# Graph network, value pass: one spread product per chunk, turn and spread ahead of the sums, scatters dealt anew

### What does this kernel compute?

```python
mx = segment_max(scores, dst)                  # the "top" of each node and head
ex = exp(scores - mx[dst])
den = maximum(segment_sum(ex, dst), 1e-08)
out = segment_sum(v[src] * (ex / den[dst])[:, :, None], dst)   # 16 features a head
x = layer_norm(x + out.reshape(N, 128) @ oW + ob)
```

### Which lines change?

The three bf16 parts of a tile's tops now lie side by side (24 columns), so one product of 24 columns a chunk replaces three accumulating ones of 8; VectorE adds the three parts up with a reduction. TensorE's body becomes turn(j+1), spread(j), total(j-2), where it was turn(j), total(j-2), spread(j). VectorE's body begins with the reduction for step j+1, and its register loads for the adds stand after the weighting of the step before. The two memsets and the splitting of the tops move from blocks of their own into the pass. The value pass issues 465 scatters instead of 494; the feed-forward issues 12 at its start and the output projection 34 instead of 24; the last layer norm issues what is left. `stage`, the ring of four and ScalarE's body are as they were.

```diff
@@ -1276,7 +1276,7 @@
     s_oh, s_rows = sem(tag + "_one_hot"), [sem(f"{tag}_rows{k}") for k in range(2)]
     s_tr, s_trc, s_ex = sem(tag + "_turned"), sem(tag + "_turned_copied"), sem(tag + "_spread")
     s_d, s_p, s_wr = sem(tag + "_differences"), sem(tag + "_weights"), sem(tag + "_weighted")
-    s_sum, s_acc = sem(tag + "_summed"), sem(tag + "_added")
+    s_sum, s_acc, s_parts = sem(tag + "_summed"), sem(tag + "_added"), sem(tag + "_parts_made")
     W = D + heads + NREL
     span = heads
     with ExitStack() as ctx:
@@ -1286,23 +1286,11 @@
         hot = sb("_hot", [P, RING, U, P])
         hot_t = ctx.enter_context(nc.sbuf_tensor(tag + "_hot_t", [P, 2, U, P], BF16))
 
-        parts = ctx.enter_context(nc.sbuf_tensor(tag + "_parts", [P, 3, NT, span], BF16))
-        rest = sb("_rest", [P, NT, span])
+        parts = ctx.enter_context(nc.sbuf_tensor(tag + "_parts", [P, NT, 3 * span], BF16))
+        rest, tops = sb("_rest", [P, NT, span]), sb("_tops", [P, U, heads])
         diff = sb("_diff", [P, 2, U, heads])
         rows = sb("_rows", [P, 2, U, D])
         weighted = sb("_weighted", [P, 2, U, W])
-        with nc.Block() as block:
-            @block.vector
-            def _(dve):
-                dve.memset(m.sums_odd[:, :, 0:W], 0.0)
-                left = m.top[:, :, 0:span]
-                for part in range(3):
-                    dve.tensor_copy(parts[:, part, :, :], left)
-                    dve.drain()
-                    if part < 2:
-                        dve.tensor_tensor(rest[:, :, :], left, parts[:, part, :, :], ALU.subtract)
-                        dve.drain()
-                        left = rest[:, :, :]
         with nc.Block() as block:
             @block.sync
             def _(sp):
@@ -1326,22 +1314,27 @@
                                          weighted[:, k, u, :], start=True, stop=True)
                     last.then_inc(s_sum, 1)
 
+                def turn(j, s):
+                    pe.wait_ge(s_oh, j + 1)
+                    for u in range(U):
+                        last = pe.transpose(m.ps_t[:, s % 2, u * P:(u + 1) * P], hot[:, s, u, :], m.ident[:, :])
+                    last.then_inc(s_tr, 1)
+
                 def body(j, s, i):
                     k = s % 2
-                    pe.wait_ge(s_oh, j + 1)
-                    for u in range(U):
-                        last = pe.transpose(m.ps_t[:, k, u * P:(u + 1) * P], hot[:, s, u, :], m.ident[:, :])
-                    last.then_inc(s_tr, 1)
-                    if began(j - 2):
-                        total(j - 2, (s + 2) % RING)
+                    if within(j + 1):
+                        turn(j + 1, (s + 1) % RING)
                     tiles = tiles_of_chunks(nc, m, ENG.PE, j)
                     pe.wait_ge(s_trc, j + 1)
                     after(pe, s_d, j - 1)
                     for u in range(U):
-                        for part in range(3):
-                            last = pe.matmul(m.ps_k[:, k, u * span:(u + 1) * span], hot_t[:, k, u, :],
-                                             parts[:, part, bass.ds(tiles[u], 1), :], start=(part == 0), stop=(part == 2))
+                        last = pe.matmul(m.ps_k[:, k, u * 3 * span:(u + 1) * 3 * span], hot_t[:, k, u, :],
+                                         parts[:, bass.ds(tiles[u], 1), :], start=True, stop=True)
                     last.then_inc(s_ex, 1)
+                    if began(j - 2):
+                        total(j - 2, (s + 2) % RING)
+                turn(0, 0)
+                pe.wait_ge(s_parts, 1)
                 in_rounds(NG, RING, body)
                 total(NG - 2, RING - 2)
                 total(NG - 1, RING - 1)
@@ -1373,14 +1366,11 @@
 
             @block.vector
             def _(dve):
-                def add(j, k):
-                    tiles = tiles_of_chunks(nc, m, ENG.DVE, j)
-                    dve.wait_ge(s_sum, j + 1)
-                    for u in range(U):
-                        a = (m.acc, m.sums_odd)[u % 2][:, bass.ds(tiles[u], 1), 0:W]
-                        dve.tensor_tensor(a, a, m.ps_o[:, k, u // 2, (u % 2) * W:(u % 2 + 1) * W].unsqueeze(1), ALU.add)
-                        if u % 2 == 1 and u < U - 1:
-                            dve.drain()
+                held = {}
+
+                def add(k, u):
+                    a = (m.acc, m.sums_odd)[u % 2][:, bass.ds(held["tiles"][u], 1), 0:W]
+                    dve.tensor_tensor(a, a, m.ps_o[:, k, u // 2, (u % 2) * W:(u % 2 + 1) * W].unsqueeze(1), ALU.add)
 
                 def weigh(j, s, i):
                     k = s % 2
@@ -1392,31 +1382,62 @@
                                       weighted[:, k, :, D:D + heads].unsqueeze(3).broadcast_to([P, U, heads, D // heads]),
                                       ALU.mult)
 
-                def differences(j, s):
-
-                    k = s % 2
+                def spread_tops(j, k):
                     dve.wait_ge(s_ex, j + 1)
-                    spread = m.ps_k[:, k, 0:U * span].rearrange("p (u h) -> p u h", u=U)
-                    dve.tensor_tensor(diff[:, k, :, :], m.R[:, cols(j), R_BIAS:R_BIAS + heads], spread[:, :, 0:heads],
-                                      ALU.subtract)
+                    dve.tensor_reduce(tops[:, :, :], m.ps_k[:, k, 0:U * 3 * span].rearrange("p (u k h) -> p u h k", u=U, k=3),
+                                      AX, ALU.add)
+
+                def differences(j, k):
+                    dve.tensor_tensor(diff[:, k, :, :], m.R[:, cols(j), R_BIAS:R_BIAS + heads], tops[:, :, :], ALU.subtract)
 
                 def body(j, s, i):
-                    if began(j - 2):
-                        add(j - 2, s % 2)
+                    k, adding = s % 2, began(j - 2)
+                    if within(j + 1):
+                        spread_tops(j + 1, 1 - k)
+                    if adding:
+                        dve.wait_ge(s_sum, j - 1)
+                        add(k, 0)
+                        add(k, 1)
+                    dve.drain()
+                    if adding:
+                        add(k, 2)
+                        add(k, 3)
+                    if within(j + 1):
+                        differences(j + 1, 1 - k)
                     weigh(j, s, i)
-                    if within(j + 1):
-                        differences(j + 1, (s + 1) % RING)
+                    if began(j - 1):
+                        held["tiles"] = tiles_of_chunks(nc, m, ENG.DVE, j - 1)
                     dve.drain().then_inc(s_wr, 1)
                     if within(j + 1):
                         dve.sem_inc(s_d, 1)
-                    if began(j - 2):
+                    if adding:
                         dve.sem_inc(s_acc, 1)
 
+                left = m.top[:, :, 0:span]
+                for part in range(3):
+                    to = parts[:, :, part * span:(part + 1) * span]
+                    dve.tensor_copy(to, left)
+                    dve.drain()
+                    if part < 2:
+                        dve.tensor_tensor(rest[:, :, :], left, to, ALU.subtract)
+                        dve.drain()
+                        left = rest[:, :, :]
+                dve.sem_inc(s_parts, 1)
+                dve.memset(m.acc[:, :, :], 0.0)
+                dve.memset(m.sums_odd[:, :, 0:W], 0.0)
+                spread_tops(0, 0)
+                dve.drain()
                 differences(0, 0)
                 dve.drain().then_inc(s_d, 1)
                 in_rounds(NG, RING, body)
                 for j in (NG - 2, NG - 1):
-                    add(j, j % 2)
+                    if j == NG - 1:
+                        held["tiles"] = tiles_of_chunks(nc, m, ENG.DVE, j)
+                    dve.wait_ge(s_sum, j + 1)
+                    for u in range(U):
+                        if u == 2:
+                            dve.drain()
+                        add(j % 2, u)
                     dve.drain()
                 dve.tensor_tensor(m.acc[:, :, 0:W], m.acc[:, :, 0:W], m.sums_odd[:, :, 0:W], ALU.add)
 
@@ -1614,6 +1635,7 @@
 
             @block.gpsimd
             def _(pool):
+                scatter_edges(m, pool, 12)
                 for i in range(NT // B):
                     apart(pool, s_var, i + 1)
                     pool.tensor_tensor(rstd[:, :], var[:, :], m.minus_half[:, 0:var.shape[1]], ALU.pow).then_inc(s_rstd, 1)
@@ -1700,12 +1722,7 @@
             dve.memset(m.top[:, :, :], -BIG)
     score_pass(nc, sem, m, "a0", m.table_vq, 2 * D, H0)
     settle_scatter(nc, m, A, sem)
-
-    with nc.Block() as block:
-        @block.vector
-        def _(dve):
-            dve.memset(m.acc[:, :, :], 0.0)
-    value_pass(nc, sem, m, "v0", H0, 494)
+    value_pass(nc, sem, m, "v0", H0, 465)
 
 
     s_deg = sem("degrees")
@@ -1737,7 +1754,7 @@
         dve.drain()
         dve.tensor_tensor(rows, rows, m.b_o[:, :].unsqueeze(1).broadcast_to([P, rows.shape[1], D]), ALU.add)
 
-    project_rows(nc, sem, m, "oproj", normalised, m.w_o[:, :], residual, scatter=24)
```

(1 more changed line is left out.)

### What did one profiled run look like?

One profiled execution on the slowest core, in us unless ns is written; L12 is line 12 of the kernel. 1 busy time (PEld: TensorE's weight loads), 2 busy tenths in 40 slices (PEclk: granted clock), 3 DMA queues, 4 the chain that ended last, 5 costly groups with the idle time before them and its releaser, 6 DMA issues. The chain is left out here.

```text
span 9165.5 us, 154803 instructions
## 1 busy us (share of the span) xinstructions
PE 6679.7 (73%) x40123; PEld 5105.5 (56%) x40123; DVE 5067.4 (55%) x17600; ACT 3077.1 (34%) x8262; POOL 4398.4 (48%) x4441
## 2 busy tenths in 40 slices
PE   6437767699461999999999946677367776577775
PEld 5136766577340555556565635555355554277775
DVE  5557777566645444444443356666655555544444
ACT  1024454488330000000000036666266664033332
POOL 1567777477775000000000047777177775077775
PEclk9656676799775999999999955555555555866565
DMA  3468888433100555555555512222322223211113
GB/s 107 85 162 280 281 282 277 107 87 86 32 1 21 183 189 182 185 183 189 181 185 182 182 40 53 53 54 54 38 54 53 54 53 45 115 53 52 52 52 49
DMA packets 584727, 1047.90 MB, mean 114 GB/s; under 512 B 168420, under 2 KB 413524, under 8 KB 549074
## 3 DMA queue, kind: packets, MB, share of 16 engines
q1 hardware_dynamic: 397602, 742.43, 25.0%
q0 software_dynamic: 155168, 284.37, 12.6%
q10 hardware_dynamic: 31248, 13.00, 0.8%
HBM read 851.64 MB, written 187.79 MB: 113 GB/s over the span
## 5 line engine op out<-in xcount | busy, mean ns | idle before, releaser
L1804 PE MATMUL ps_o<-hop_parts,hop_adj 128*128 128x384 bf16 x12985 | 2164.4, 327 | 225.3 <-DVEq L1838 225.3
L1804 PEld LDWEIGHTS ps_o<-hop_parts,hop_adj 128*128 128x128 bf16 x12985 | 1274.2, 98 | 1076.1 <-DVEq L1838 213.4
L1002 POOL TENSOR_TENSOR ln_l_rstd<-ln_l_var,minus_half 128x50 f32<-128x50 f32 x4 | 33.5, 8366 | 2539.4 <-DVE ln_l_var L986 2539.4
L2008 POOL DMA_INDIRECT g2p_got<-table_g,src_idx x832 | 827.1, 994 | 424.0 <-issue 234.4
L1452 POOL DMA_INDIRECT r_got<-table_r,rel_idx x832 | 818.5, 984 | 437.5 <-issue 229.1
L2008 POOL DMA_INDIRECT g1p_got<-table_g,src_idx x832 | 823.4, 990 | 335.4 <-issue 235.9
L725 POOL DMA_INDIRECT adj_dram<-t_val,t_idx x782 | 837.0, 1070 | 295.4 <-issue 253.3
L1056 POOL DMA_INDIRECT a_got<-table_vq,src_idx x832 | 812.9, 977 | 335.6 <-issue 237.7
L948 ACT COPY g1w_t<-ps_t 128x512 f32<-128x512 f32 x5 | 2.9, 586 | 2568.6 <-PE ps_t L932 2568.6
L2159 DVE TENSOR_TENSOR gat_sums<-gat_sums,ps_o 128x132 f32 (+1 forms) x1560 | 454.4, 291 | 380.9 <-issue 364.1
L1842 DVE TENSOR_REDUCE hop_total<-ps_o 128x128 f32<-128x384 f32 x265 | 147.7, 557 | 897.5 <-PE ps_o L1813 776.9
(11 more groups left out here) (508 smaller groups left out, 13922.5 us busy)
## 6 DMA issues: line engine op xcount, KB each, us to landing
hop_adj<-adj_dram SPq DMA_DIRECT2D x265, 1568.0 KB, 6.8
adj_dram<-zeros SPq DMA_DIRECT2D x53, 1568.0 KB, 8.8
acc<-key_dram SPq DMA_DIRECT2D x208, 256.0 KB, 4.4
rows_dram<-a_got SPq DMA_DIRECT2D x208, 256.0 KB, 4.3
v_rows<-rows_dram SPq DMA_DIRECT2D x208, 256.0 KB
table_r<-rel_o SPq DMA_DIRECT2D x50, 512.0 KB, 2.6
a_got<-table_vq,src_idx POOLq DMA_INDIRECT x832
g1p_got<-table_g,src_idx POOLq DMA_INDIRECT x832
```

What stands on the lines that cost most here:

```text
L1804: last = pe.matmul(bank(at), adj[slot][:, s * P:(s + 1) * P], rows(hop, s), start=(s == 0), stop=(s == TILES - 1 and extra))
L2008: pool.indirect_dma_start(got[:, j % STEPS, u, :], None, table, bass.IndirectOffsetOnAxis(ap=m.src_idx[:, c:c + 1], axis=0)).then_inc(s_ga ...
```

### How fast was the old version?

| | |
|---|---|
| time, median of 3 (lowest, highest) | 9170.51 us (9157.24, 9172.81) |
| profiled execution: its own time | 9167.02 us |
| its span | 9165.5 us |
| busy share of the span: TensorE, weight load, VectorE, ScalarE, GpSimd | 73%, 56%, 55%, 34%, 48% |
| first and last spread product of the value pass begin at | 1729.7 us, 2373.5 us |
| 1730 to 2050 us: TensorE, VectorE, ScalarE, GpSimd busy of 320 us | 306.36, 196.35, 266.75, 242.30 us |
| the same stretch: granted clock of TensorE | 0.98 |
| adjacency scatters: number, first and last issue | 782, 1723.8 and 2903.3 us |

### What happened to the run time?

The kernel now needs 5.2% more time.

The changed kernel took 9647.9 us (9639.83 to 9653.54, 5 runs) against 9172.81 us (9157.24 to 9181.55, 5 runs): the ratio is 1.0519, 95% interval 1.0504 to 1.0533. It is slower by about 475 us; 9670 us was forecast, within 9430 to 9760.

A forecast was written before the change was run, and what follows sets the result against it. TensorE set the pace before; after, a closed loop with ScalarE at a lowered clock: 208 x (5.6 - 3.1) = about +520 us, less some 20, plus perhaps 10, gives +510, 9680 us; stated 9670 us, range 9430 to 9760.

The forecast's parts named there:

- The closed loop: Value pass: with four one-hot buffers TensorE waits every step for the whole one-hot, about 4.5 us a step at full clock.
- At the full clock: Case with TensorE's clock full throughout: a value-pass step of about 4.5 us, +290 us, kernel 9460 us.
- The clock: Value pass: TensorE near 60% busy gets the lower clock level, as another pass 69% busy had 0.50; step about 5.6 us.
- The size of a step: Value pass at the lower clock: 2.1 + 1.0 + 0.6 + 1.9 = 5.6 us a step, against 3.1 before.
- TensorE sets the pace: Value pass before: TensorE's work fills the 3.11 us step; cutting products removes about 0.8 us, alone giving ScalarE's 2.8 us.
- 20 us off: End of the value pass: the pass before ended on GpSimd's 494 scatters, now 465 and hidden; some 20 us less.
- 10 us for the 29 scatters dealt to later stages: Later stages: 29 scatters of 1.27 us each moved there add perhaps 10 us.

### Why was the prediction right, and where its steps missed?

**The cause.** The changed kernel is slower because TensorE and ScalarE take turns in the value pass: with four one-hot buffers and the turn taken a step ahead, ScalarE begins the next one-hot only when TensorE's sums are done, and TensorE goes on only when that one-hot is made. A step takes 5.54 us instead of 3.11. With a fifth buffer and nothing else changed the kernel took 9111.14 us instead of 9647.9: the whole loss is gone.

**The closed loop: right.** The prediction said that TensorE, turning step j+1's one-hot straight after the sums of step j-3, would wait for all of ScalarE's making of it, since with four buffers that one-hot may be begun only when those sums are done. In the changed kernel TensorE waits 2.17 us a step for Relu, the last part of the one-hot, and ScalarE waits 2.86 us a step for the sums. With five buffers TensorE's wait is 0.57 us, ScalarE's is gone, and a step takes 3.00 us. At the full clock the prediction put a step in the loop at 4.5 us and the kernel at 9460 us; with unused products added that kept the clock at 1.00 they were 4.59 us and 9436.89 us.

**The clock: right in its outcome, too simple in its reason.** The prediction put the granted clock at the lower level because another pass, 69% busy, ran at 0.50, and here the busy share would be near 60%. It was 61% (193.83 of 320 us), at 0.60. With the unused products the clock was 1.00, the step 4.59 us instead of 5.54 us and the kernel 211 us faster, so the clock did cost about 0.95 us a step. But with the single product alone, in the old order, TensorE was 59% busy (176.38 of 300 us) at a clock of 1.00, so the busy share that a trace shows was no reason to expect the lower level. The outcome was in part luck. In the changed kernel the turn took sometimes 1.12 and sometimes 0.66 us, so the level changed back and forth. On this the Trainium skill, page "TensorE: Matmul & The Clock Gate", section "What's actually happening", says that the throttled state is the default and that activity releases it; the run with added products agrees, 0.60 to 1.00.

**The size of a step: 5.6 us forecast, 5.54 us measured.** At the lower clock its terms were 2.1 (one-hot), 1.0 (turn), 0.6 (products) and 1.9 us (sums). From start to start in one traced step they are 0.04 + 2.12, 0.91, 0.29 and 2.26 us, 5.62 us together; the mean is a little less, as some turns ran at the upper level. The products were put at twice their time and the sums too low. The 1.86 us taken for the sums is from the start of the old pass (at 1738.83 us); the sums just before had taken 2.13 us and the ones just after took 1.22, so the clock most likely rose within them. The two misses nearly cancel, and that is luck.

**"TensorE sets the pace" before: true by very little.** The prediction said that with a third of the products, and VectorE's register loads moved away from in front of its adds, a step would fall to ScalarE's 2.8 us. The five-buffer run has both: its step is 3.00 us, and ScalarE waits 49.6 / 165 = 0.30 us of it for VectorE. The single product alone gives nothing: with the loads left where they were, a step took 3.17 us, and TensorE waited 1.27 us of one for VectorE. In the kernel before TensorE was busy 306.36 of 320 us, 2.98 us a step, and VectorE had 2.95 us of work and gaps of its own; the reduction added 0.25 us to that. This did not move the forecast, as the loop was longer than either.

**What stands around the steps: one term right, one too small, one left out.** The prediction took 20 us off, because the old pass ended on GpSimd's scatters and the longer one would hide them: behind the last spread product 35.7 us became 16.4, 19.3 less. It added 10 us for the 29 scatters dealt to later stages, and about 26 us was measured: from the degrees to the second layer the kernels with the new dealing took 540.5, 538.8 and 540.1 us, those with the old one 513.1 and 514.7 us. That is 0.9 us for each of the 29, where one takes GpSimd 1.27 us. The earlier end of these scatters bought nothing, as GpSimd had issued its 465 by 2341 us, 515 us ahead of the last spread product. The prediction had no term for what the change saves ahead of the steps: from the block ahead of the pass to the first spread product took 35.0 us with the two memsets (6.06 us each) in front, and 16.8 us with them moved into the pass, 18.2 less. Its sum gave 9680 us, of which it stated 9670; 520 us of that was for the steps, and they cost 502.2.

### What carries over to other kernels?

When a consumer is moved a step ahead in a ring of buffers, count the buffers. Here the sums done just before a turn were those of three steps earlier in the old order and of four in the new one. A distance of three in a ring of four, or of four in a ring of five, left the one-hot time to be made beside other work (3.11 and 3.00 us a step); a distance of four in a ring of four did not (5.54 us). Such a loop shows as two waits of equal count, 188 each in 188 steps, in which each engine waits for the other; the longest waits of the trace may only be its consequence, as VectorE's were here: 3.34 us a step, and 0.75 with a fifth buffer. And before an engine's work is cut, check with the trace whether another one is level with it (2.98 and 2.95 us here).

### What was not expected of the hardware?

With the single product alone TensorE kept a granted clock of 1.00 while 59% busy in steps of 3.17 us, with an idle stretch of 1.27 us in a step; in the changed kernel it had 0.57 to 0.60 while 61% busy in steps of 5.54 us, with one idle stretch of 2.16 us. Seven unused bf16 products of 512 columns a step, 1.67 us, brought it back to 1.00 and made the kernel 211 us faster. What decides between the two levels here was not tried.
